# Embedding fields of a two-layer interaction brought to (d, batch row) order through off-chip memory

## What was changed

The four transposes a group (`turn_e`) and their PSUM bank are gone. Instead the tile's fields are written once from `ext` to an off-chip buffer `e_room` (2048 runs of 39 values) and read back into `e_sb`, (d, batch row) on partitions. Both transfers are issued by the queue that also issues the `left` and `right` loads: the store ahead of the tile's first loads, the read behind the right-hand loads of the tile's first group, after a wait for the store. `spread` makes 8 tensor_scalar multiplies a group from SBUF to SBUF, in place of 4 tensor_tensor multiplies that read PSUM, and comes one chunk after the group's start. The order of the batch rows inside a tile changes in two access patterns, and the next tile's `ext` waits for the store of this one.

```diff
+NSUB = TILE // BB
 def turn_entries():
-    e = [[("e", q, 0)] for q in range(GS)]
-        out = out + (tile[q // GROUPS + 1] if turns_first(q) else []) + (z[q - 1] if q else []) + e[q]
+        out = out + (tile[q // GROUPS + 1] if turns_first(q) else []) + (z[q - 1] if q else [])
...
+        e_sb = [sb(f"e_sb{p}", [P, NSUB, NF]) for p in range(2)]
+        e_room = nc.dram_tensor("e_room", (2, D, TILE, NF), F32, kind="Internal").ap()
...
+            def store_e(t):
+                sp.wait_ge(s_ext, 3 * (t + 1))
+                if t >= 2:
+                    sp.wait_ge(s_e_in, 16 * (t - 1))
+                sp.dma_start(e_room[t % 2].rearrange("d b f -> b d f"), ext[:, :, 0:NF]).then_inc(s_e_out, 16)
+
+            def load_e(t):
+                sp.wait_ge(s_e_out, 16 * (t + 1))
+                if t >= 2:
+                    sp.wait_ge(s_diag, (t - 1) * GROUPS)
+                sp.dma_start(e_sb[t % 2][:, :, :].rearrange("p n f -> p (n f)"),
+                             e_room[t % 2].rearrange("d (i n) f -> (d i) (n f)", n=NSUB)).then_inc(s_e_in, 16)
+
             for q in range(GS):
                 if q % GROUPS == 0:
+                    store_e(q // GROUPS)
                     sp.wait_ge(s_turned_a, 2 * (q // GROUPS + 1))
                     sp.wait_ge(s_turned_d, 2 * (q // GROUPS + 1))
                 if q > 0:
                     load_left(q)
                 for i in range(1, CHUNKS):
                     load_right(q * CHUNKS + i)
+                if q % GROUPS == 0:
+                    load_e(q // GROUPS)
...
-                        turn_bank("tile", t, b)[0:TURNED, :].rearrange("r (d n b) -> r d n b", d=4, b=BB))
+                        turn_bank("tile", t, b)[0:TURNED, :].rearrange("r (d b n) -> r d n b", d=4, b=BB))
...
             def extend_early(t):
                 if t:
                     act.wait_ge(s_turn, 4 * t)
+                    act.wait_ge(s_e_out, 16 * t)
...
-                b0 = g * GB + j * BB
-                nc.scalar.copy(z_sb[t % 2][:, :, b0:b0 + BB].rearrange("n m b -> n b m"),
+                nc.scalar.copy(z_sb[t % 2][:, :, :].rearrange("n m (b s) -> n s b m", s=NSUB)[:, g * SUB + j],
...
-            def spread(q, j):
-                if j == 0:
-                    dve.wait_ge(s_m, q + 1)
+            def spread(q):
+                t, g = divmod(q, GROUPS)
+                dve.wait_ge(s_e_in, 16 * (t + 1))
                 if q >= 2:
-                    dve.wait_ge(s_z, (q - 2) * SUB + j + 1)
-                e_m = turn_bank("e", q, 0)[:, j * NF:(j + 1) * NF].unsqueeze(1)
-                nc.vector.tensor_tensor(diag[q % 2][:, j, :, 0:NF], e_m.to_broadcast([P, BB, NF]),
-                                        own[:, :].unsqueeze(2).to_broadcast([P, BB, NF]),
-                                        ALU.mult).then_inc(s_diag, 1)
+                    dve.wait_ge(s_z, (q - 1) * SUB)
+                for c in range(BB):
+                    last = nc.vector.tensor_scalar(diag[q % 2][:, :, c, 0:NF], e_sb[t % 2][:, g * SUB:(g + 1) * SUB, :],
+                                                   own[:, c:c + 1], None, ALU.mult)
+                last.then_inc(s_diag, 1)
...
-                    if q > 0 and i == 0:
-                        for j in range(SUB):
-                            spread(q - 1, j)
...
                     multiply(c + 3)
+                    if i == 1:
+                        spread(q)
...
-                    if i == 3:
-                        turn_e(q)
```

More of the change, by code:

```diff
@@ L253, in cin_tower @@
         s_x1 = sem("s_x1")
-        s_m = sem("s_m")
+        s_e_out = sem("s_e_out")
+        s_e_in = sem("s_e_in")
         s_diag = sem("s_diag")
@@ L622, in _ @@
                         take_look(1)
-            for j in range(SUB):
-                spread(GS - 1, j)
         @block.tensor
@@ L633, in take_turn @@
                         pe.wait_ge(s_turned_d if j % 2 else s_turned_a, 2 * n + j // 2 + 1)
-                    elif kind == "e":
-                        pe.wait_ge(s_diag, (n + 1) * SUB)
                     else:
@@ L661, in layer1 @@
                 last.then_inc(s_l1, 1)
[L663 to L669, removed]
             def interact(q, j):
@@ L673, in interact @@
                     pe.wait_ge(s_x1, q + 1)
-                pe.wait_ge(s_diag, q * SUB + j + 1)
+                if j == 0:
+                    pe.wait_ge(s_diag, q + 1)
                 nc.tensor.matmul(take_turn("z", q, j)[:, 0:BB * MX], x1_sb[q % 2][:, j, :],
```

## What the kernel has to compute

```python
e = jnp.stack([tbl_0[ids[:, 0]], ..., tbl_38[ids[:, 38]]], axis=1)     # 512 x 39 x 16
def _cin(X0, weights):                       # weights W0: (39*39, 128), W1: (39*128, 128)
    Xi, res = X0, []
    for W in weights:
        z = jnp.einsum('bmd,bnd->bdmn', X0, Xi).reshape(B, D, M0 * Xi.shape[1])
        Xi = jnp.einsum('bdp,po->bod', z, W)
        res.append(Xi)
    return jnp.sum(jnp.concatenate(res, axis=1), axis=-1)
h = jnp.concatenate([_cin(e, [W0, W1]), dense_ctx], axis=1)
h = jnp.maximum(h @ W_top1 + b_top1, 0.0)
h = jnp.maximum(h @ W_top2 + b_top2, 0.0)
y = h @ W_top3
```

## Where the time went without the edit

| What | Value |
|---|---|
| Median of 3 runs | 272.35 us |
| Profiled execution: its own time, its span | 273.25 us, 271.2 us |
| TensorE matmul busy | 247.2 us (91%) |
| VectorE busy | 135.9 us (50%) |
| ScalarE busy | 95.2 us (35%) |
| GpSimd busy | 135.9 us (50%) |
| Mean granted TensorE clock | 0.937 of full speed |

### One profiled run, no edit

One profiled execution on the slowest core, in us unless ns is written; L12 is line 12 of the kernel. 1 busy time (PEld: TensorE's weight loads), 2 busy tenths in 40 slices (PEclk: granted clock), 3 DMA queues, 4 the chain that ended last, 5 costly groups with the idle time before them and its releaser, 6 DMA issues.

```text
span 271.2 us, 4680 instructions
## 1 busy us (share of the span) xinstructions
PE 247.2 (91%) x1912; PEld 221.2 (82%) x1912; DVE 135.9 (50%) x208; ACT 95.2 (35%) x164; POOL 135.9 (50%) x143
## 2 busy tenths in 40 slices
PE   4559893789998989999999999999999999999997
PEld 4426882479997978999989899998988999999695
DVE  1757896349785356845144854613285717043000
ACT  2337033101347254331636333137163422223403
POOL 4777777778777777777777777740000000000000
PEclk9965896558999999999999999999999999999999
DMA  4595000277773177773016767500377760000000
GB/s 139 125 370 184 7 6 9 50 221 224 206 213 85 43 235 226 224 217 93 9 29 206 208 208 225 160 7 0 97 225 233 227 213 2 0 2 0 0 2 0
DMA packets 22524, 33.43 MB, mean 123 GB/s; under 512 B 5344, under 2 KB 8805, under 8 KB 22376
## 3 DMA queue, kind: packets, MB, share of 16 engines
q1 hardware_dynamic: 18088, 32.01, 37.3%
q0 software_dynamic: 4416, 1.14, 4.3%
HBM read 6.53 MB, written 0.00 MB: 24 GB/s over the span
## 4 chain that ended last, share of the span: by engine, by line
PE 71%; POOL 11%; DMA 6%; ACT 5%; issue 4%; SPq 1%; DVE 1%
PE bank L659 34%; PE bank L685 13%; POOL emb L333 11%; PE bank L675 11%; PE bank L646 4%; PE bank L702 2%; DMA left<-turned 2%; ACT ext L349 2%; PE bank L667 2%; ACT z_sb L387 2%; DMA right<-turned 2%; DMA emb<-in_tbl,ids 1%; SPq L298 1%; DMA ids<-in_ids 1%; DVE turned L340 1%
## 5 line engine op out<-in xcount | busy, mean ns | idle before, releaser
L333 POOL DMA_INDIRECT emb<-in_tbl,ids x138 | 135.5, 982 | 43.9 <-issue 41.8
L659 PE MATMUL bank<-wr,right 117*128 117x128 f32 x768 | 96.2, 280 | 1.3 <-DVE right L508 1.3
L659 PEld LDWEIGHTS bank<-wr,right 117*128 117x128 f32 x768 | 93.0, 196 | 4.1 <-DVE right L508 1.9
L508 DVE TENSOR_TENSOR right<-right,bank 117x1024 f32<-117x1024 f32 x48 | 58.0, 1215 | 21.9 <-DMA right<-turned 21.9
L387 ACT COPY z_sb<-bank 128x320 f32<-128x320 f32 x64 | 39.9, 722 | 58.2 <-PE bank L675 58.2
L518 DVE TENSOR_TENSOR diag<-bank,own 128x312 f32<-128x312 f32 x64 | 26.4, 474 | 50.2 <-PE bank L667 50.2
L675 PE MATMUL bank<-diag,x_sb 128*128 128x320 f32 x128 | 40.3, 436 | 1.3 <-ACT z_sb L387 1.3
L685 PEld LDWEIGHTS bank<-z_sb,w 128*128 128x128 f32 x312 | 37.5, 192 | 2.7 <-ACT z_sb L387 0.6
L685 PE MATMUL bank<-z_sb,w 128*128 128x128 f32 x312 | 39.1, 277 | 0.4 <-ACT z_sb L387 0.4
L675 PEld LDWEIGHTS bank<-diag,x_sb 128*128 128x128 f32 x128 | 21.5, 190 | 7.8 <-issue 3.1
L376 ACT COPY bank<-left 117x512 f32<-117x512 f32 x15 | 8.9, 592 | 41.2 <-DMA left<-turned 41.2
(11 more groups left out here) (70 smaller groups left out, 142.1 us busy)
## 6 DMA issues: line engine op xcount, KB each, us to landing
right<-turned SPq DMA_DIRECT2D x96, 234.0 KB
left<-turned SPq DMA_DIRECT2D x45, 78.0 KB
w<-in_w SPq DMA_DIRECT2D x1, 2496.0 KB, 9.3
emb<-in_tbl,ids POOLq DMA_INDIRECT x138, 2.4
wt<-in_wt SPq DMA_DIRECT2D x2, 512.0 KB
z_sb<-in_tbl SPq DMA_DIRECT2D x9, 62.5 KB
right<-in_w SPq DMA_DIRECT2D x1, 448.0 KB, 3.0
right<-in_w_mirror SPq DMA_DIRECT2D x1, 448.0 KB, 5.5
```

Source lines behind the costliest of these rows:

```text
L333: nc.gpsimd.indirect_dma_start(out=emb[:, t % NE, f * D:(f + 1) * D], out_offset=None, in_=A[f"tbl_{f}"], in_offset=bass.IndirectOffsetOnA ...
L508: nc.vector.tensor_tensor(right[rc % NR][0:R], right[rc % NR][0:R], ps_left[q % 2][0:R, :].unsqueeze(1).to_broadcast([R, 2, COLS]), ALU.mu ...
L659: last = nc.tensor.matmul(x[:, j * O:(j + 1) * O], prod[:, j * P:(j + 1) * P], wr[0:r, k, :], start=(k == 0 and j == 0), stop=(k == KT - 1 ...
```

## Expected

TensorE was taken to bound the kernel from about 61 us, with gathers nearly as long. Tile 3's transposes about 1.2 us later, less 1.85 us won in the last five groups, gave -0.7 us: 271.5 us, 8 in 10 between 267.5 and 275.5.

## Measured

The kernel now needs 3.0% more time.

The changed kernel takes 279.79 us (median of 4 runs, 278.28 to 282.4) against 271.96 us before: a ratio of 1.0296, 95% interval 1.025 to 1.0342. The profiled execution has a span of 277.9 us against 271.2 us.

What follows compares the result with a forecast made beforehand.

Steps and rivals of the forecast that it cites:

- no change or a small gain as the likeliest case: Whole kernel: 271.5 us predicted; chances 0.40 for faster by over 0.5%, 0.33 for within 0.5%, 0.27 for slower.
- That the transposes are worth 5.9 us (0.37 us a group): On TensorE: dropping a group's four transposes saves 0.37 us in full; sixteen groups make 5.9 us.
- That spread slows the gathers by 0.6 us a group, 6.2 us in all: Ten groups before tile 3's gathers end: eight small VectorE operations a group delay GpSimd's gathers 0.6 us, 6.2 us together.
- not 0.14: In the new spread: each of the eight small tensor_scalar operations a group was estimated to take 0.14 us.
- the 55% that the four large operations at tile 0 had cost: Share of VectorE operation time assumed lost to gathers: 1.9 of 3.45 us, carried over to the new spread.
- That the gathers have 5 us of slack before tile 3: Before tile 3's transposes (187.7 us): the gathers can fall some 5 us behind before TensorE comes later.
- the 3 that were named: Before tile 2's transposes: the gathers were read to have a slack of some 3 us.
- The 6.7 us of TensorE's waits for the last copy into `ext`: Four TensorE waits, 6.7 us, for each tile's last copy, cited where gathers were said to run nearly as long as TensorE allows.
- That the store costs 2 to 3 us at tile 0, hidden later, and 0.7 us beyond: Ahead of tile 0's first loads: 2 to 3 us, vanishing in tile 3's wait; loads behind later stores, 0.7 us either way.
- The slower side that was named: Spread blocks the gathers for its whole length, 1.1 us a group; tile 3 comes 6 us late, about 276 us; slower: 0.27.
- The prediction's main sum: Whole kernel: tile 3's transposes about 1.2 us later, last five groups win 1.85 us; sum -0.7 us, given as 271.5 us.

## Afterwards

### Why the prediction was wrong

The prediction was 271.5 us, within 267.5 to 275.5, with no change or a small gain as the likeliest case; the measured time is 279.8 us, 7.8 us slower than before.

The main cause of the slowdown is that the new `spread`, eight VectorE operations a group that read SBUF alone, holds up GpSimd's gathers, and TensorE waits for the gathers ahead of its transposes for tiles 2 and 3 (the turns of these tiles). The last gather is issued at 193.2 us instead of 179.5, and the gathers make up 53% of the chain of work that ended last, where GpSimd had 11% before. Eight such operations a group, added unused to the kernel before with its transposes and without any off-chip transfer, alone cost 5.4 us (277.7 us). With the off-chip way kept and only `spread` fed from PSUM in its old form and place, the kernel took 267.8 us, 12.0 us less than the changed kernel, and its gathers were back at a mean of 978 ns from 1081. In the kernel before, too, each of the 15 gathers that took over 1.0 us ran beside a VectorE operation with all inputs in SBUF, while its own `spread`, which reads PSUM, left the gathers beside it at 0.94 us.

- *That the transposes are worth 5.9 us (0.37 us a group).* Too small. The runs of matmuls next to them are slower as well, which the kernel before shows in its own timeline of TensorE:

```profile
221.16 1.95 PE L659 MATMUL bank<-wr,right 117*128 117x128 f32 x16
223.04 0.44 PE L667 MATMUL bank<-ident,turned 39*128 39x39 f32 x4
223.41 1.60 PE L685 MATMUL bank<-z_sb,w 128*128 128x128 f32 x12
224.85 1.06 PE L659 MATMUL bank<-wr,prod 78*128 78x128 f32 x8
...
227.08 1.95 PE L659 MATMUL bank<-wr,right 117*128 117x128 f32 x16
228.87 1.24 PE L675 MATMUL bank<-diag,x_sb 128*128 128x320 f32 x4
229.95 1.50 PE L685 MATMUL bank<-z_sb,w 128*128 128x128 f32 x12
231.28 0.94 PE L659 MATMUL bank<-wr,right 117*128 117x128 f32 x7
```

  From start to start, 16 layer-1 matmuls ahead of the transposes take 1.88 us against 1.79, and 12 of layer 2 behind them 1.44 against 1.33. With the 0.37 that is 0.57 us a group, 9.1 us in all. Between the two kernels with store and read, one with the transposes and one without them (and with spread fed by ScalarE), lie 8.6 us (276.4 and 267.8). That is close to 9.1 and above 5.9, though the two also differ in the clock at tile 1's turn, which is worth 1.6 us in their traces.

- *That spread slows the gathers by 0.6 us a group, 6.2 us in all.* This is the step that failed and decided the outcome: the mechanism was right, the size was half of what was measured. The 138 gathers were busy 13.6 us longer (149.1 against 135.5), over the 11 groups in which they run 1.24 us a group. Two parts of the estimate failed. Eight operations take 1.77 us (0.22 us each, not 0.14, for which the prediction had no row). And most of that is lost, not the 55% that the four large operations at tile 0 had cost (three of 0.81 us and one of 1.02, 3.45 us together): at 99.5 us a gather beside 1.79 us of operations took 2.40 us instead of 0.94. In nine of the 11 groups the gather ended 0.67 to 0.69 us after the last of the eight operations, so it was held until they were all done. The Trainium skill, page "SBUF — State Buffer", section "SBUF: two separate sides", says that a VectorE operation in a two-port mode, or one with two SBUF inputs against a GpSimd operation that reads SBUF, holds a port pair shared with GpSimd for the whole instruction. By that rule, the traces agree for a tensor_tensor with two SBUF inputs (mean gather 1115 ns, and 284.7 us in all) and for the form with one input in PSUM (978 ns). That the tensor_scalar form, with a mean of 1081 ns, ran in a two-port mode is not shown by any run here.

- *That the gathers have 5 us of slack before tile 3.* Right. 13.7 us late with 5 us of slack puts tile 3's transposes 8.7 us later than 188.1 us, at 196.8; they began at 196.70. Before tile 2 it was 2.5 us, near the 3 that were named: that tile's last gather is issued 8.3 us later than before the change, and the transposes begin 5.9 us later. The 6.7 us of TensorE's waits for the last copy into `ext` were no sign of late gathers, though: 4.5 us of them stand at tile 0, and at the later turns of the kernel before ScalarE did not wait for a gather at all.

- *That the store costs 2 to 3 us at tile 0, hidden later, and 0.7 us beyond.* Wrong in place and size. The first layer-1 matmul on a `right` product was not later (55.2 us against 57.4). But with store and read alone, read by nobody, the kernel took 276.4 us, 4.0 us more. In its trace 3.8 us stand between the turns of tiles 1 and 2, from two sources. 2.1 us come because the `left` loads behind the store are late, ScalarE waits for them ahead of its `z_sb` copies, and TensorE waits for those copies (4.4 us over the whole span instead of 1.3). Another 1.6 us is the lower clock in the transposes at tile 1's turn.

- *What the prediction left out: the clock.* At the three turns of the changed kernel TensorE came out of a wait of 1.7 to 3.9 us, and the clock granted after the two longest was 0.50 and 0.57 of full speed. A tile's 16 transposes took 3.35 to 3.75 us instead of 2.05, so each turn cost 1.3 to 1.7 us beyond its wait. Only the 1.3 us at tile 3's turn reach the time, as TensorE waits for the gathers at the turns of tiles 2 and 3 in any case. The store that goes out beside these transposes is not needed for it: with the eight operations added to the kernel before, and no store, they took 3.65 us at tile 2's turn (clock 0.51).

- *The slower side that was named*, spread's operations blocking the gathers for their whole length with 276 us as the time, is what happened. It was given too little weight, and it was still short by 3.8 us, as its 1.1 us a group rests on the same 0.14 us an operation. (The prediction's main sum, 272.35 less 0.7 us, is also 271.65 and not 271.5.)

The removal of the transposes pays where no gathers run: from tile 3's turn to the end the changed kernel is 1.9 us faster. Five groups at 0.57 us less the 1.3 us of the turn at the lower clock would be 1.6.

Open: the new place of `spread`, ahead of the tile 0 comparisons that the table look-up waits for, was not tried by itself. TensorE waits there 2.9 us in the changed kernel. That does not add to the changed kernel's own time, since TensorE still came 2.7 us too early for the gathers at tile 3's turn. But the run that won 12.0 us back had spread in its old place too, so a part of the first 3.7 of those 12.0 us (tile 0 to the turn of tile 1) may be the place's. The eight operations added to the kernel before put tile 3's turn 4.4 us later and not 8.6 as in the changed kernel, since the gathers lost 9.5 us instead of 13.7. They met a gather in each of the 11 groups there too, but in three groups it took only 1.08 or 1.09 us. These three gathers began 0.66 to 0.71 us into the run of eight, while in both kernels those that took over 2 us began at most 0.48 us into it; why that matters was not settled.

### What to carry to other kernels

Before moving work to VectorE operations whose tensors all lie in SBUF, look whether GpSimd issues indirect DMAs at the time and how much slack they have; feeding one input from PSUM kept the same work harmless here. Price a removed group of small matmuls from start to start over its neighbours, not by its own row. As far as the two places tried here show, a store put on a queue of loads costs what the first load behind it has no slack for, and a gap in which that queue waits anyway is the place for it.

### What the runs showed of the hardware that was not expected

- A tensor_tensor of 128 x 156 with both inputs in SBUF held up gathers at least as much as a tensor_scalar of the same shape: mean gather 1115 against 1081 ns, with eight operations taking 1.93 and 1.79 us.
- Four small transposes among 128-column matmuls cost 0.57 us, of which 0.20 us fell on the matmuls before and behind them.
- A gather that met the eight tensor_scalar operations ended 0.67 to 0.69 us after the last of them in nine of 11 groups, so the gaps between eight separate operations of 0.22 us did not let it through.
- The length of TensorE's wait does not tell by itself whether its clock falls. At the turn of tile 1 the changed kernel waited 1.74 us and its transposes took 3.40 us (granted clock 0.56). Before the change it was 1.19 us and 2.05; with the store and read alone 1.18 us and 3.65 (clock 0.51); with the off-chip way and spread fed from PSUM 2.08 us and 2.05 (clock 1.00).
